# A slab convolution, x added by accumulating DMAs and 18 evicted channels, in an eight-core depthwise block kernel

## The chip, the cores and the metric

One Trainium2 chip, all 8 cores. The time is device microseconds of the slowest core. Each core runs the same program on its own share of the data; there is no traffic between cores. Half of the batch (16 images) and a quarter of the channels (32 of 128) fall to each core.

## The reference

The input x has shape (32, 128, 32, 32), all in float32.

```
xn  = group_norm(x), 32 groups of 4 channels, eps 1e-5, no affine part
x3  = depthwise 3x3(xn) + b3;  x5 = depthwise 5x5(xn) + b5;  x7 = depthwise 7x7(xn) + b7
g   = mean over the pixels of (w_pw . concat(x3, x5, x7) + b_pw)      # one row of 128 per image
h   = mish(g @ w_a1.T + b_a1);   weights = softmax(h @ w_a2.T + b_a2)  # three numbers per image
out = x + weights[0]*x3 + weights[1]*x5 + weights[2]*x7
```

The three weights of an image need the means of all 128 channels, so each core must read all of x for its 16 images (8.4 MB) to get them, though it convolves only its own 32 channels. The means of the convolutions are not taken from their outputs: they follow from sums over edges, corners and the whole of x (here "features") multiplied by sums of taps ("reach").

## The kernel before

**The convolution.** TensorE does the three depthwise convolutions of a channel together. A channel's normalised pixels lie in `xT` with 4 rows by 32 columns on the 128 partitions and (8 blocks of rows, 16 images) along the free axis. A block of 4 output rows takes input of its own block and of the blocks above and below, so `convolve(c)` makes three matmuls into one PSUM bank: `own` (12 slots of 32 columns, 384 columns), `up` (192) and `dn` (192), 768 columns in all (L1001). The band matrices, with 24 slots per channel, come from memory in 8 loads of 4 channels (`load_bands`, L314), in a ring of three.

**Getting the input in place.** x of the core's own channels is loaded twice before the convolution: as rows for the statistics (`load_x(0)`, L328) and as pixels in the layout of the matmul (`load_pixels`, L319). The mean and scale of each channel and image are spread over the partitions by matmuls with ones (`spread_over`, L942), and DVE adds and multiplies them onto the pixels (`centre` L672, `normalise` L677), 4 channels at a time. x is loaded a third time, whole, as `xres` (L355), to be the residual.

**Order of the work.** Everything is ordered by hand, one program per engine, with semaphores. SP issues nearly all loads and stores, in order: x of quarter 0, constants, pixels, bands 0, pixels, bands 1, x of quarters 1 to 3 with bands between (bands 3 and later wait for the convolution to have freed a slot of the ring). DVE and ACT take the statistics (L624, L400, L407), POOL sums strips of x (L535 to L556), and `gate_steps` puts the small matmuls of the means and the gate between the matmuls of channels 11 to 22. ACT evicts channels 0 to 21 with three instructions each (L420, L422), for which 6 PSUM banks are in turn; a channel waits for the bank of the channel six before it.

**The end.** Once the weights `wt` are there (L829), 12 units of 1 to 4 channels are mixed: ACT scales the 3x3 part (L432, L438), DVE adds the 5x5 and 7x7 parts onto x (`add_five` L846, `add_seven` L854), POOL adds the 3x3 part (L614; the last unit on DVE, L862), and SP stores the unit (L362). Channels 22 to 31 are mixed from PSUM.

```python
for u in range(len(UNITS)):
    add_five(u)
    if u:
        add_seven(u - 1)
add_seven(len(UNITS) - 1)
```

Of the kernel before, what the change touches and what calls it, by code (L numbers as in the profile page):

```python
# [7 lines left out]
B, C, H, W = 32, 128, 32, 32  # L8
PIX = H * W
P = 128  # L10
# [5 lines left out]
TAP0 = (0, 9, 34)  # L16
PAD = 3
NH = 32
# [21 lines left out]
OUT_SLOTS = [(0, 0), (1, 0), (1, 1), (0, 1), (2, 0), (2, 1), (2, 2), (2, 3), (0, 2), (1, 2), (1, 3), (0, 3)]  # L40
UP_SLOTS = [OUT_SLOTS[s] for s in (0, 1, 2, 4, 5, 6)]
DN_SLOTS = [OUT_SLOTS[s] for s in (5, 6, 7, 9, 10, 11)]
BAND_SLOTS = [(0, k, r) for k, r in OUT_SLOTS] + [(-1, k, r) for k, r in UP_SLOTS] + [(1, k, r) for k, r in DN_SLOTS]
NS = len(BAND_SLOTS)
TW = NS * W
N0 = len(OUT_SLOTS) * W

QUAD = 4
QUADS = OC // QUAD
# [3 lines left out]
EVICTED = 22  # L53
# [4 lines left out]
DVE_ALL = (11,)  # L58

POOL_DONE = {u: n + 1 for n, u in enumerate(u for u in range(len(UNITS)) if u not in DVE_ALL)}  # L60
XPITCH = (BLK + 1) * BC
XLEN = OC * XPITCH + BC

Y_CHANS = 8
# [6 lines left out]
RW = NF + 1  # L71


BAND_RING = 3
CONV_BANKS = 6
# [3 lines left out]
SCALE_BANKS, REACH_BANKS = (2, STAT_BANK), (0, 1)  # L79
MEAN_BANK = GATE_BANK  # L80


def _constants():
    ident = np.eye(P, dtype=np.float32)
    same = np.arange(P)[:, None] // GROUP == np.arange(P)[None, :] // GROUP
    group_mean = same.astype(np.float32) / GROUP


    tap_sel = np.zeros((TAPS, NK, RW), np.float32)
# [8 lines left out]
    lane_sum = np.zeros((P, (2 * NQ - 1) * OC), np.float32)  # L98
    lane_sum[np.arange(P), (NQ - 1) * OC + np.arange(P) % OC] = 1
    bq_mask = (np.arange(P)[:, None] // OC == np.arange(NBQ)[None, :]).astype(np.float32)  # L100
    return {"ident": ident, "group_mean": group_mean, "tap_sel": tap_sel.reshape(TAPS, -1), "bq_mask": bq_mask,
            "lane_sum": lane_sum}


def _band_taps(octet):


    lo, hi = REACHED[octet]
    at = np.full((ROWS * OCT_W, hi - lo, NS), TAPS)
# [12 lines left out]
def build(nc, t):
# [3 lines left out]
    with ExitStack() as ctx:  # L126
# [8 lines left out]
        x_pix = sb("x_pix_sb", [P, OC, BLK * BC])  # L135
        xT = sb("xT", [P, XLEN])
        t3 = sb("t3", [P, OC - EVICTED, P])

        bands = sb("bands", [P, BAND_RING * QUAD, W, NS])

        ident = sb("ident_sb", [P, P])
        group_mean = sb("group_mean_sb", [P, P])
        lane_sum = sb("lane_sum_sb", [P, (2 * NQ - 1) * OC])
        bq_mask = sb("bq_mask_sb", [P, NBQ])
        tap_sel = sb("tap_sel_sb", [TAPS, NK * RW])
        w_taps = sb("w_taps_sb", [TAPS, NQ, P])
# [11 lines left out]
        bn6 = sb("bn6", [P, NJ, 2, 6])  # L158
# [25 lines left out]
        b_weighted = sb("b_weighted", [P, NK, OC])  # L184
# [4 lines left out]
        def x_slot(q):  # L189
# [3 lines left out]
        xres = stage[:, 1, :, :].rearrange("p j x -> p (j x)").rearrange("p (c x) -> p c x", x=P)  # L193

        y_places = [stage[:, 0, :, :].rearrange("p j x -> p (j x)"), x_pix[:, :, :].rearrange("p c x -> p (c x)"),
                    stage[:, 2, :, :].rearrange("p j x -> p (j x)")]

        def y_outer(first, n):

            place, at = divmod(first, Y_CHANS)  # L200
            return y_places[place][:, 2 * P * at:2 * P * (at + n)].rearrange("p (c x) -> p c x", x=2 * P)

        def y_seven(first, n):
            place, at = divmod(first, Y_CHANS)
            at += 2 * Y_CHANS
            return y_places[place][:, P * at:P * (at + n)].rearrange("p (c x) -> p c x", x=P)

        def three_weighed(first, n):

            if first < EVICTED:  # L210
                return y_outer(first, n)[:, :, 0:P]
            return t3[:, first - EVICTED:first - EVICTED + n, :]

        xdata = xT[:, BC:XLEN].rearrange("p (c k b) -> p c k b", k=BLK + 1, b=BC)

        def set_size(g):
            return SETS[g].stop - SETS[g].start
# [6 lines left out]
        def conv_bank(c):  # L224
            return (c + 4) % CONV_BANKS
# [869 lines left out]
```

## Time and profile before

| | us |
|---|---|
| median of 2 runs | 96.55 (96.07 to 97.03) |
| the profiled execution, its own time | 95.67 |
| its span on the slowest core (core 5) | 93.9 |
| spans of the 8 cores | 88.9 to 93.9 |
| PE busy, DVE, ACT, POOL | 65.8, 60.4, 42.3, 45.3 |
| moved by DMA | 20.40 MB |

The profiled execution is 1.77 us longer than its span; the median is 0.88 us above the profiled one. PE is TensorE, PEld its weight loads, DVE VectorE, ACT ScalarE, POOL GpSimd, SP the engine that issues DMAs. A float32 matmul stands in the trace as two records, so a channel of the convolution is six of them.

### The profile page before, as it was taken

The page shows a single profiled execution, that of the slowest core. Times are in us where ns is not written, and L with a number is a line of the kernel's source. Part 1 is how long each engine was busy: PE and PEld are TensorE (multiplying, and loading weights), DVE is VectorE, ACT ScalarE, POOL GpSimd, SP SyncE. Part 2 cuts the span into 40 slices and gives each one's busy share as a digit, 9 for nine tenths or more (in the row PEclk, how much of TensorE's full clock was granted, in tenths as well). Part 3 has the DMA queues.
Part 4 walks back from the last instruction along what each step waited for, and adds up shares of the span by engine and source line. Part 5 has one row for each costly group of instructions (what it writes and reads, how often), then busy time and mean ns, then how long its engine had stood idle before and what let it go on. Part 6 is the DMA issues. An engine that isn't in the chain of part 4 may idle for free.

```text
span 93.9 us, 1104 instructions; the slowest of 8 cores (88.9 to 93.9 us)
## 1 busy us (share of the span) xinstructions
PE 65.8 (70%) x272; PEld 50.0 (53%) x272; DVE 60.4 (64%) x129; ACT 42.3 (45%) x120; POOL 45.3 (48%) x83
## 2 busy tenths in 40 slices
PE   0008927505999869999978589199999999994000
PEld 0008916005777557688846456279776877772000
DVE  3736677330347999998344099996041559999990
ACT  6992000000306627075599999806133469542000
POOL 4000093990130000979599881966000286995780
PEclk9999996555559999999999999985555999999965
DMA  2899927898999999998999973989670002232363
GB/s 47 227 305 238 314 67 128 216 351 308 303 266 214 233 374 359 358 318 273 248 274 333 359 197 103 267 346 384 176 187 17 0 0 112 112 134 90 119 217 115
DMA packets 10928, 20.40 MB, mean 217 GB/s; under 512 B 1924, under 2 KB 7511, under 8 KB 10666
## 3 DMA queue, kind: packets, MB, share of 16 engines
q1 hardware_dynamic: 10922, 20.33, 71.3%
q14 instruction: 4, 0.03, 0.1%
q8 instruction: 2, 0.03, 0.1%
HBM read 18.23 MB, written 2.10 MB: 216 GB/s over the span
## 4 chain that ended last, share of the span: by engine, by line
DMA 27%; DVE 26%; PE 19%; SPq 18%; issue 4%; POOL 2%; ACT 1%; DVEq 0%; ACTq 0%; POOLq 0%
PE ps L1001 14%; DMA x_pix_sb<-x_pix_dram 13%; DMA stage<-x_rows_dram 13%; DVE stage L854 8%; SPq L335 8%; DVE stage L846 6%; SPq L314 5%; DVE bn L624 5%; DVE xT L677 2%; DVE x_pix_sb L672 2%; PE ps L902 2%; SPq L328 1%; SPq L332 1%; SPq L326 1%; PE ps L921 1%
## 5 line engine op out<-in xcount | busy, mean ns | idle before, releaser
L1001 PE MATMUL ps<-bands,xT 128*128 128x192 f32 (+1 forms) x192 | 50.0, 413 | 3.6 <-ACT x_pix_sb L422 2.3
L1001 PEld LDWEIGHTS ps<-bands,xT 128*128 128x128 f32 x192 | 35.2, 204 | 14.5 <-issue 5.0
L624 DVE BATCH_NORM_STATS2 bn<-stage 128x6 f32<-128x512 f32 x26 | 16.2, 679 | 8.6 <-DMA stage<-x_rows_dram 8.6
L535 POOL TENSOR_TENSOR strips<-stage 128x144 f32<-128x144 f32 (+2 forms) x10 | 4.1, 427 | 22.8 <-DMA stage<-x_rows_dram 22.8
L420 ACT ACTIVATE stage<-ps,b_own_sb 128x128 f32<-128x128 f32 x28 | 8.7, 364 | 7.0 <-PE ps L1001 7.0
L1010 PE MATMUL ps<-ones_sb 128*128 128x128 f32 x22 | 4.5, 394 | 7.5 <-DMA stage<-x_rows_dram 7.5
L677 DVE TENSOR_TENSOR xT<-x_pix_sb,ps 128x512 f32<-128x512 f32 x8 | 5.5, 686 | 5.6 <-PE ps L942 5.3
L539 POOL TENSOR_TENSOR strips<-stage 128x192 f32<-128x192 f32 (+2 forms) x12 | 7.2, 618 | 2.4 <-DMA stage<-x_rows_dram 2.4
L1010 PEld LDWEIGHTS ps<-ones_sb 128*128 128x128 f32 x22 | 4.3, 306 | 7.4 <-issue 7.4
L376 ACT ACTIVATE reach<-ps 128x450 f32<-128x450 f32 x1 | 0.5, 547 | 16.9 <-PE ps L912 16.9
L548 POOL TENSOR_TENSOR strips<-strips 128x192 f32<-128x192 f32 (+3 forms) x12 | 7.7, 640 | 0.9
L672 DVE TENSOR_TENSOR x_pix_sb<-x_pix_sb,ps 128x512 f32<-128x512 f32 x8 | 5.4, 681 | 3.8 <-DMA x_pix_sb<-x_pix_dram 1.9
L438 ACT ACTIVATE t<-ps,bmix,wt 128x128 f32<-128x128 f32 x10 | 4.1, 456 | 4.2 <-PE ps L1001 3.3
L563 POOL TENSOR_TENSOR prod<-feats,reach 128x588 f32<-128x588 f32 x3 | 4.0, 1330 | 4.2 <-ACT reach L378 4.1
L614 POOL TENSOR_TENSOR stage<-stage 128x512 f32<-128x512 f32 (+1 forms) x4 | 4.9, 1229 | 2.1 <-DVE stage L854 1.1
L510 POOL TENSOR_TENSOR scale<-var_eps,minus_half 128x4 f32<-128x4 f32 (+1 forms) x3 | 4.3, 1431 | 2.4 <-DVE var_eps L650 2.4
L371 ACT ACTIVATE bands<-ones_sb 128x3072 f32<-128x3072 f32 x2 | 5.4, 2745 | 0.0
L912 PE MATMUL ps<-tap_sel_sb,w_taps_sb 83*128 83x150 f32 x8 | 2.4, 476 | 4.3 <-DMA bq_mask_sb<-bq_mask_dram 4.3
L601 POOL TENSOR_TENSOR b_weighted<-b_own_sb,wt 128x30 f32<-128x30 f32 x1 | 0.7, 736 | 9.5 <-DVE wt L829 9.5
L422 ACT ACTIVATE stage<-ps,b_own_sb 128x128 f32<-128x128 f32 x14 | 5.2, 369 | 0.0
L912 PEld LDWEIGHTS ps<-tap_sel_sb,w_taps_sb 83*128 83x128 f32 x8 | 2.0, 329 | 5.8 <-DMA bq_mask_sb<-bq_mask_dram 5.8
L420 ACT ACTIVATE x_pix_sb<-ps,b_own_sb 128x128 f32<-128x128 f32 x16 | 5.0, 376 | 0.0
(88 smaller groups left out, 92.4 us busy)
## 6 DMA issues: line engine op xcount, KB each, us to landing
stage<-x_rows_dram SPq DMA_DIRECT2D x14, 512.0 KB, 12.8
bands<-bands_dram SPq DMA_DIRECT2D x16, 168.0 KB, 6.2
bands<-bands_dram SPq DMA_DIRECT2D x16, 132.0 KB, 8.7
stage<-x_tiles_dram SPq DMA_DIRECT2D x1, 2048.0 KB, 11.0
x_pix_sb<-x_pix_dram SPq DMA_DIRECT2D x1, 1536.0 KB, 12.6
out_dram<-stage SPq DMA_DIRECT2D x5, 256.0 KB, 2.1
stage<-x_rows_dram SPq DMA_DIRECT2D x4, 256.0 KB, 10.8
out_dram<-stage SPq DMA_DIRECT2D x5, 128.0 KB, 1.7
```

Of the source, the lines that this page charges most:

```text
L335: sp.dma_start(flat(dst), t[name][:, :]).then_inc(consts_in, 16)
L371: nc.scalar.activation(bands[:, slot * QUAD:(slot + 1) * QUAD, :, :].rearrange("p c w s -> p (c w s)"), ones[:, 0:1].broadcast_to((P, QUAD ...
L420: nc.scalar.activation(places[:, k, :, :, :], slots[:, 0:3:2, rows, :], ACT.Identity, bias=b_own[:, k, c:c + 1])
L539: nc.gpsimd.tensor_tensor(strips[:, js, 1, 3 * g:3 * g + 3, :], cols[:, :, :, 0:H // 2], cols[:, :, :, H // 2:H], ALU.add).then_inc(strip_ ...
L548: nc.gpsimd.tensor_tensor(lines[:, :, :, 0:n], lines[:, :, :, 0:n], lines[:, :, :, n:2 * n], ALU.add).then_inc(strip_step[q], 1)
L624: last = nc.vector.bn_stats(bn6[:, j, half, :], x_slot(q)[:, j, half * 512:half * 512 + 512])
L672: nc.vector.tensor_tensor(pixels(quad), pixels(quad), per_image(MEAN_BANK, quad), ALU.add).then_inc(centred, 1)
L677: nc.vector.tensor_tensor(xdata[:, quad * QUAD:(quad + 1) * QUAD, 0:BLK, :], pixels(quad), per_image(SCALE_BANKS[int(quad * QUAD >= PIX_PA ...
L846: nc.vector.scalar_tensor_tensor(own, five, wt[:, 1:2], own, ALU.mult, ALU.add).then_inc(five_added, 1)
L854: nc.vector.scalar_tensor_tensor(own, seven, wt[:, 2:3], own, ALU.mult, ALU.add).then_inc(mixed, 1)
L1001: ins = nc.tensor.matmul(dst, xT[:, x_at:x_at + P], rhs, start=(n == 0), stop=(n == 2))
L1010: nc.tensor.matmul(ps[:, SCALE_BANKS[0], 0:P], ones[:, :], ones[:, :], start=True, stop=True)
```

## The change

- **Convolution in slabs.** A channel's pixels are cut into windows of 4 rows that begin every 4 rows, in two parities that are 2 rows apart. A pair of output rows then needs only its window and a neighbour, and four matmuls do a channel, of 192, 192, 128 and 128 columns: 640 in all. The bands have 10 slots instead of 24 and are loaded for 8 channels at a time (4 loads).
- **No pixels from memory.** x of the own channels is loaded once, one octet of channels (all 16 images) per row block. DVE normalises it as rows with the mean and scale as scalars per partition (`normalise`), TensorE transposes the windows into PSUM (`turn`: 18 transposes of 128x128 for each of octets 0 and 1, 9 for each of octets 2 and 3) and ACT and DVE copy them to `xT` (`place`). The other parity of octets 2 and 3 is made by two DMAs inside the SBUF each (`shift`). Octet 0 has a set of statistics of its own, so it does not wait for the others.
- **Constants** come in three packs of 128 partitions. The taps are spread to lanes on ACT; `reaches` now makes 7 matmuls instead of 4.
- **Evictions.** Channels 0 to 17 are evicted, 384 columns in one instruction without bias; 4 banks are in turn. Channels 18 to 31 stay in 8 banks and are mixed from there; channels 26 to 31 wait for an earlier unit to be mixed.
- **The end.** ACT writes weight times 3x3 part plus bias to `mix` for each channel by itself, DVE adds the 5x5 and 7x7 parts to `mix`, one right behind the other, and POOL issues DMAs that add `mix` to the output in memory (24 channels), which SP had filled with x by a memory-to-memory DMA. Units 0 and 7 are mixed onto x in the SBUF, unit 8 (channels 30, 31) takes all three parts on DVE. POOL computes nothing here.
- **Warm-ups.** 18 instead of 11 matmuls at the start, which no longer wait for x.

The core of the diff:

```diff
-UNITS = [(0, 4), (4, 4), (22, 2), (8, 4), (24, 2), (12, 4), (16, 4), (20, 2), (26, 2), (28, 2), (30, 1), (31, 1)]
+EVICTED = 18
+UNITS = [(0, 4), (4, 4), (14, 4), (18, 4), (22, 2), (8, 6), (24, 4), (28, 2), (30, 2)]
+WEIGH_ORDER = (1, 2, 3, 4, 5, 0, 6, 8, 7)
+FROM_X = (0, 7)
+WHOLE = 8
...
 @block.sync
-load_x(0)
...
+load_x(0, range(1))
+sp.dma_start(packs["pack_b"][:, :], t["pack_b"][:, :]).then_inc(consts_in, 16)
+load_x(0, range(1, 2))
+sp.dma_start(x_slot(0)[:, 2:NJ, :], t["x_rows"][0, 2:NJ, :, :].rearrange("j p x -> p j x")).then_inc(x_in[0][NJ - 1], 16)
+load_bands(0)
+load_x(1)
+load_x(2)
+load_bands(1)
+load_x(3)
+sp.dma_start(packs["pack_g"][:, :], t["pack_g"][:, :]).then_inc(gate_in, 16)
+load_bands(2)
+shift(2)
+load_bands(3)
...
+sp.dma_start(t["out"][:, KEPT_FROM:OC - KEPT_FROM, :],
+             t["x_tiles"][:, KEPT_FROM:OC - KEPT_FROM, :]).then_inc(out_filled, 16)
 @block.scalar
+def evict(c):
+    act.wait_ge(conv_done, c + 1)
+    nc.scalar.copy(y_place(c, 1), ps[:, conv_bank(c), 0:N0]).then_inc(evicted, 1)
...
+    for c in range(first, first + n):
+        last = nc.scalar.activation(mix[...], y3..., ACT.Identity, bias=bmix[:, c:c + 1], scale=wt[:, 0:1])
 @block.gpsimd
+pool.wait_ge(out_filled, 16)
+for u in DMA_ADDED:
+    first, n = UNITS[u]
+    pool.wait_ge(mixed, u + 1)
+    nc.gpsimd.dma_start(t["out"][:, first:first + n, :], mix[:, first:first + n, :],
+                        accum_op=ALU.add).then_inc(accumulated, 16)
 @block.vector
+def normalise(octet):
+    nc.vector.tensor_scalar(xn[:, octet % XN_SLOTS, PAD * W:PAD * W + PIX], x_slot(0)[:, octet, :],
+                            neg_mean[:, 0, octet:octet + 1], scale[:, 0, octet:octet + 1],
+                            ALU.add, ALU.mult).then_inc(normed, 1)
...
+    add_values(u, 1).then_inc(five_added, 1)
+    dve.wait_ge(five_added, u + 1)
+    add_values(u, 2).then_inc(mixed, 1)
 @block.tensor
+for n, (parity, m) in enumerate(windows_of(octet)[g]):
+    at = (2 * m + parity) * PAIR * W
+    last = nc.tensor.matmul(ps[:, bank, n * P:(n + 1) * P], xn[:, octet % XN_SLOTS, at:at + WIN], ident[:, :],
+                            start=True, stop=True, is_transpose=True)
...
+steps = ((0, 1, slice(1, 6, 2), MIDDLE_SECOND), (1, 0, slice(0, 6, 2), FIRST_MIDDLE),
+         (0, 0, slice(1, 6, 4), FIRST), (1, 1, slice(0, 5, 4), SECOND))
+for n, (parity, m, places, slots) in enumerate(steps):
+    ins = nc.tensor.matmul(pairs[:, :, places, :], xT[:, c, parity, m * BC:m * BC + P], rhs, start=(n == 0), stop=(n == 3))
```

TensorE's order of the small work between the matmuls of the channels is, after the change: the statistics of octets 1 to 3 in channels 0 and 1, the transposes of octet 1 in channels 3 to 5, of octet 2 in 7 to 9, of octet 3 in 11 to 13, the statistics of the other quarters in 10 to 13, the means gathered in 14 and 15, the hidden layer in 15, the logits after the first matmul of channel 17. ACT copies the first transposes and evicts; among its evictions stand the sums and squares of four row blocks.

## Rows read from the trace of the kernel before

**Rows 1.** The page: busy tenths, granted clock and DMA in 40 slices of 2.35 us.
```profile
PE   0008927505999869999978589199999999994000
PEclk9999996555559999999999999985555999999965
DMA  2899927898999999998999973989670002232363
GB/s 47 227 305 238 314 67 128 216 351 308 303 266 214 233 374 359 358 318 273 248 274 333 359 197 103 267 346 384 176 187 17 0 0 112 112 134 90 119 217 115
```
**Rows 2.** The chain that ended last, in order of time: start, us, what.
```profile
16.13 12.60 DMA x_pix_sb<-x_pix_dram
...
41.83 12.36 DMA stage<-x_rows_dram
...
62.10 0.22 PE ps L893 x2
...
69.20 3.50 PE ps L1001 x8
...
73.04 0.24 PE ps L937 x2
...
77.90 0.66 DVE stage L854
...
90.94 0.58 DVE stage L862
```
**Rows 3.** Timeline of the opening: start, us, engine, line, operation, count, idle before.
```profile
5.80 3.70 SPq L335 DMA_DIRECT2D w_taps_sb<-w_taps_dram  x1
6.15 2.50 DVE L624 BATCH_NORM_STATS2 bn<-stage 128x6 f32<-128x512 f32 x4 [2.08 <-DMA stage<-x_rows_dram]
7.47 4.51 PE L1010 MATMUL ps<-ones_sb 128*128 128x128 f32 x22 [7.47 <-DMA stage<-x_rows_dram]
...
13.06 0.21 DVE L630 BATCH_NORM_AGGREGATE stat<-bn 128x2 f32<-128x12 f32 x1
...
16.10 1.03 POOL L510 TENSOR_TENSOR scale<-var_eps,minus_half 128x4 f32<-128x4 f32 x1 [1.63 <-DVE var_eps L650]
...
22.08 2.37 PE L912 MATMUL ps<-tap_sel_sb,w_taps_sb 83*128 83x150 f32 x8 [4.27 <-DMA bq_mask_sb<-bq_mask_dram]
...
25.95 4.26 PE L1001 MATMUL ps<-bands,xT 128*128 128x384 f32 x13
```
**Rows 4.** L1001 alone by stretch: us, PE busy, PEld busy, clock, DMA share, GB/s.
```profile
25.50:28.50 3.00, 2.55 (x7) 2.22 (x8) 0.53 1.05 275
...
46.00:49.00 3.00, 2.33 (x10) 1.66 (x11) 1.00 0.89 244
...
73.00:85.50 12.50, 12.31 (x54) 9.19 (x54) 1.00 0.22 82
```
**Rows 5.** Timeline from the last rows of x to the mixing.
```profile
58.30 1.64 POOL L539 TENSOR_TENSOR strips<-stage 128x192 f32<-128x192 f32 x2 [2.39 <-DMA stage<-x_rows_dram]
...
74.08 0.23 DVE L829 TENSOR_SCALAR wt<-sm 128x3 f32<-128x3 f32 x1
...
76.58 0.81 ACT L438 ACTIVATE t<-ps,bmix,wt 128x128 f32<-128x128 f32 x2 [0.90 <-POOL bmix L606]
...
77.82 0.74 DVE L854 SCALAR_TENSOR_TENSOR stage<-stage,wt 128x512 f32<-128x512 f32 x1
...
80.84 1.21 DVE L846 SCALAR_TENSOR_TENSOR stage<-x_pix_sb,wt,stage 128x512 f32<-128x512 f32 x1
81.47 1.71 POOL L614 TENSOR_TENSOR stage<-stage,x_pix_sb 128x512 f32<-128x512 f32 x1
```
**Rows 6.** Groups by form: mean ns of one behind the busy time.
```profile
L846 DVE SCALAR_TENSOR_TENSOR stage<-ps,wt,stage 128x256 f32<-128x256 f32 x4 | 1.9, 476 | 1.0 <-ACT t L438 1.0
...
L376 ACT ACTIVATE reach<-ps 128x450 f32<-128x450 f32 x1 | 0.5, 547 | 16.9 <-PE ps L912 16.9
```
**Rows 7.** DMA issues: count, KB each, median us from issue to landing.
```profile
out_dram<-stage SPq DMA_DIRECT2D x5, 128.0 KB, 1.7
```

More of the change, by code:

```diff
@@ L426, in weigh @@
             def weigh(u):
                 first, n = UNITS[u]
+                act.wait_ge(bias_mixed, BMIX)
+                if u == WHOLE:
+                    act.wait_ge(x_kept_in, 32)
+                    for i in range(n):
+                        own = x_at(u)[:, i, :]
+                        last = nc.scalar.activation(own, own, ACT.Identity, bias=bmix[:, first + i:first + i + 1])
+                    last.then_inc(weighed, 1)
+                    return
                 if first < EVICTED:
-                    act.wait_ge(evicted, (first + n) // 2)
@@ L431, in weigh @@
[L431 to L432 removed]
+                    act.wait_ge(evicted, first + n)
                 else:
                     act.wait_ge(conv_done, first + n)
[L435 to L439 removed]
@@ L743, in _ @@
+            nc.vector.memset(bands[:, 0, :, :].rearrange("p w x -> p (w x)"), 0.0).then_inc(bands_zeroed[0], 1)
+            row_stats(0, 0)
+            aggregate(0, range(1))
             deviations(0)
-            spread_out(0, neg_mean[:, 0, :], slice(0, OC))
             variances(0)
-            dve.wait_ge(spread_banks, 1)
-            centre(0)
-            dve.wait_ge(scale_ready[0], 1)
-            for part, chans in enumerate(SCALE_PARTS):
-                spread_out(1, scale[:, 0, :], chans)
@@ new lines, in _ @@
+            row_stats(2, 1)
+            place(1, 3)
+            normalise(2)
+            product_sums(0)
+            row_stats(2, 2)
+            normalise(3)
+            row_stats(2, 3)
+            aggregate(2, range(NJ))
+            row_stats(3, 1)
+            row_stats(3, 2)
+            deviations(2)
+            row_stats(3, 3)
+            aggregate(3, range(1, NJ))
+            row_strips(3, slice(0, NJ))
+            variances(2)
+            column_strips(3, slice(0, NJ))
+            product_sums(1)
@@ L904, in gather_means, with turn_free @@
                 if q == LAST_Q:
                     last.then_inc(gate_pe, 1)
-            def reaches():
-                pe.wait_ge(consts_in, 16 * len(const_small))
-                for q in range(NQ):
-                    out = ps[:, REACH_BANKS[q // 3], q % 3 * NK * RW:(q % 3 + 1) * NK * RW]
-                    last = nc.tensor.matmul(out, w_taps[:, q, :], tap_sel[:, :], start=True, stop=True)
-                last.then_inc(reach_ready, 1)
+            def turn_free(item):
+                if item >= 2:
+                    pe.wait_ge(placed[item % 2], item // 2)
@@ new lines, in reaches @@
+            def reaches(part):
+                pe.wait_ge(consts_in, 16)
+                pe.wait_ge(taps_spread, 2)
+                if REACH_BANKS[part] in REACH_BANKS[:part]:
+                    pe.wait_ge(reach_copied, REACH_BANKS.index(REACH_BANKS[part]) + 1)
+                columns = REACH_PARTS[part]
+                for n, i in enumerate(range(NREACH)[columns]):
+                    out = ps[:, REACH_BANKS[part], n * NK * RW:(n + 1) * NK * RW]
+                    last = nc.tensor.matmul(out, lane_taps[:, i, :], tap_sel[:, :], start=True, stop=True)
+                last.then_inc(reached, 1)
@@ L1012, in _ @@
+            pe.wait_ge(first_in, 16)
             group_means(0)
+            nc.tensor.matmul(ps[:, 0, 0:P], ones[:, :], ones[:, :], start=True, stop=True)
             group_vars(0)
+            reaches(0)
             pe.wait_ge(zeroed, 4)
-            spread_over(0, 1, MEAN_BANK, slice(0, OC))
-            reaches()
-            for part, chans in enumerate(SCALE_PARTS):
-                spread_over(1, 2 + part, SCALE_BANKS[part], chans)
+            for g in range(NG):
+                turn(0, g)
```

1090 lines of the change are left out of this document (630 added, 460 removed).

## The prediction, made blind

> **What bounds the kernel now.** I read the page's slices first [rows 1]. They show three regimes. Until about 58 us the DMA engines are at 0.7 to 0.9 of their time and move about 270 GB/s, while PE is idle or waits in between and falls to the lower clock twice. From 64 to 73 us DMA is slack and PE runs at the lower clock. From 74 us PE is busy until 85.5, and DMA does little.
>
> The chain of waits says the same by name [rows 2]: 12.60 us for the pixels, then 12.36 us for rows of x, then PE, then from 74.3 us an unbroken row of DVE mixing up to 91.5. The timeline of the opening gives the start of the convolution, 25.95 us [rows 3]; the same view later gives the landing of the last rows of x, 58.3 us (POOL starts there, released by that DMA), and the weights, ready at 74.3 [rows 5]. So the last rows of x set the weights, 16.0 us later, and the weights set the mixing, 17.2 us of DVE; the last store and the end of the program take 2.4 us more, to 93.9. So the parts to follow are bytes ahead of the last row of x, the start of the convolution, PE's work, and the mixing.
>
> **Bytes.** Up to slice 25 the page's rates add up to 15.05 MB in 58.7 us [rows 1], 265 GB/s counted from 2 us. In the slices from 11.7 to 18.8 us the rate falls to 67, 128 and 216: SP sits in the issue of the constants, 3.70 us for one of 83 partitions [rows 3]. Without these three slices the rate is 283 GB/s. The change takes out 2.1 MB of pixels and 2.9 MB of bands, and moves the residual behind x. What now stands ahead of the last row of x: 8.39 MB of x, 1.02 MB of bands (2 of 4), 0.40 MB of packs: 9.81 MB. At 265 to 283 GB/s it lands at 36.7 to 39.0 us, 19 to 21 us earlier. I take 38.5. With the 16.0 us that follow today, the weights would be ready at 54.5. SP's 26 issues up to there wait only for bands that are zeroed at the start. The shift DMAs, the fill of the output (1.6 MB, read and written) and the last bands go behind x, where [rows 1] shows room.
>
> **The opening.** x's first block has landed at 6.15 us today, and its statistics take 2.50 / 2 = 1.25 us [rows 3]. From the aggregate to the scale it takes 17.13 - 13.06 = 4.1 us (matmuls, three small DVE steps, POOL's power). That puts scale 0 at 11.5. `normalise` of 1024 elements is bound from above by two operations of 512 at 0.74 [rows 5], 1.5, and from below by half of it; I take 0.9, nearer the lower end because it has one input tensor instead of two, so 12.4. Then 18 transposes. A transpose is one or two records of 128 columns; the warm-ups took 4.51/22 = 0.205 us a record [rows 3], so 0.2 to 0.4 each; at one record 3.7, at two 7.4; I take 0.2, because the transposes only move data, so 16.1. The three first `reaches` lie beside the scale; the other four, at 2.37/4 = 0.59 each [rows 3], stand ahead of channel 0: 2.4 less what overlaps nothing, so **channel 0 starts at 18.5**, between 15.5 (full clock) and 22.3 (two records). The last copy of a group to `xT`, some 0.7 like DVE's operation of the same 512 elements, is hidden by the reaches. Bands 0 are 2.8 MB into the stream, 12.7 us, hidden.
>
> **PE's work from there.** Nine channels took 12.31 us at the full clock in 54 records [rows 4]: 1.37 us a channel, 0.89 ns a column and record. 640 instead of 768 columns give 1.14. Against it stands the weight load, eight instead of six a channel: two records of 8 columns with their own weights took 0.22 [rows 2], so a record does not go below 0.11, just under the 0.114 of 128 columns. The bounds are 1.14 (columns only) and 1.37 (a record of 128 costs one of 192, 0.171). I take 1.19; 32 channels make 38.1. At the lower clock 1920 columns took 3.50 us [rows 2], 1.82 ns, twice as much. Today channel 0 starts at 0.53 [rows 4] and PE is at full clock from slice 12 on, 28.2 us [rows 1], 2.3 us behind its first matmul at 25.95; the same lag, taken as 2.6 because a slice is coarse, costs 1.3 of lost work. Transposes of octets 1 to 3: 36, at 0.114 (one record) to 0.23 (two), 4.1 to 8.3; I take 0.17, 6.1. Small matmuls: three sets of statistics (8 records each), hidden weights 8, gathering 14, hidden layer 6, logits 4: 56 records at 0.11, 6.2.
>
> 18.5 + 38.1 + 1.3 + 6.1 + 6.2 = **70.2** if PE never waits. It has four banks to run ahead of ACT's evictions; an eviction of 384 columns is bound from above by 0.547 for 450 [rows 6], so ACT's 18 evictions take under 9.8 of the 35 us that they spread over, and 12 copies of 512 about 7.5; the rest is room for four sums and four squares of 1024 elements. The waits that can show are the first normalised octet 1 in channel 3, the third quarter's statistics in 12 and 13 and the means in 14 and 15. By the schedule PE reaches the gathering at about 48 and the last row's data (38.5) needs DVE's remaining statistics, strips and product sums, about 9 us. They meet; I give 1.0 for waits: 71.2.
>
> **The end.** The logits are after channel 17's first matmul; 14.75 channels remain, 17.5 us, and the weights come 1.0 us behind the logits (73.28 to 74.31) [rows 2, 5]. DVE has for a unit of four channels 0.66 + 0.74 = 1.40 (512 elements, the second behind the first) [rows 2, 5], and for a pair from PSUM 0.9 at 0.476 each less an overlap [rows 6]. Five units of four, three pairs, the unit of six (2.0), the two additions of 3x3 parts (1.1) and the last pair's third part (0.6) make 7.0 + 2.7 + 2.0 + 1.1 + 0.6 = 13.4, with 0.6 for the bias 14.0. Today such an operation is 0.74 alone and 1.21 beside POOL's addition [rows 5]; POOL adds nothing now, and that is where the mixing gets cheaper. ACT has 32 channels, two in 0.81 [rows 5]: 13.0. Both are shorter than PE's 16.5. So the end is PE's: channels 30 and 31 done at 71.2, then the last pair on DVE, 0.9 + 0.6, and the store with the end, 2.4 as today: **span 75.1**. With the 1.77 of the profiled run 76.9; the median stood 0.88 above it: **77.5**.
>
> A second reading comes out close: weights by the x path 54.5, plus 16.5, 1.5 and 2.4, is 74.9. PE and DMA are within a microsecond of each other, so neither alone gives much more.
>
> The accumulating DMAs have no row. The last one, unit 6, can be issued some 2 us before PE's last matmul, so it has 2 + 1.5 + 2.4 = 6 us of cover. A store of 128 KB takes 1.7 [rows 7]; from below the cost is nothing, from above, if reading and adding makes it three times a store of twice the size, 10 us, which would add 4. I take nothing.
>
> **A rule about the clock.** The rows say that after a stretch at 0.53 PE needed some 2.3 us of convolution to be at full clock [rows 1, 4], and that it stayed at 5 tenths from 63.4 to 72.8 with PE in use [rows 1]. The change puts 18 transposes ahead of channel 0 and 36 among channels 3 to 13. The Trainium skill, "TensorE: Matmul & The Clock Gate", Part 4 (PE-mode transpose), says that transposes do not count as PE being busy for the clock; the trace has none, so no row bears on it. It says too, in its Terms, that the transpose mode is four times faster for float32, which would favour the one-record price.
>
> **The rivals.**
>
> - *Weights late.* DMA moves only the page's mean of 217 GB/s: 9.81 MB end at 47.2, weights at 63.2, then 0.6 for the bias, ACT's 13.0, behind its last scaling DVE's two last pairs (0.9 + 0.45 + 1.5) and 2.4: 82.1, and 84.7 in the median. For it: 8 cores read at once, and the rates fall to 214 in places [rows 1]. Against it: those are where SP waits for a slot of the ring. Chance 0.18, 82 to 87.
> - *Matmuls of 128 columns cost 192 and transposes two records*: 5.8 + 2.2 more, 85.5. Against it the 0.11 [rows 2]. Chance 0.10.
> - *All small terms fall well*: start at 15.5, 1.14 a channel, one record each: 3.0 + 1.6 + 2.0 less, which is 70.9; further down the x path holds, and DVE's own 14.0. Chance 0.14, 68 to 72.
> - *Slower than before, by the clock.* Mixed with transposes, PE stays at the lower clock from channel 0 to 13: 14 x 1.19 + 6.1 + 3 = 25.8 us of work done twice as slowly, 103. It decides from 19 us of such work on. For it: [rows 1] shows 9 us in a row at 5 tenths with PE busy. Against it: there PE had stood idle just before (slice 25 is at 1 tenth), and from 46 to 49 us, with 2.33 of 3.00 us used, the clock was 1.00 [rows 4]. Chance 0.04; a partial fall, 84 to 94, 0.08.
> - *It does not speed the end*: PE's remaining work hides DVE's gain. That is inside my forecast, which counts none of it.
>
> **How the numbers follow.** Forecast 77.5, own range 72 to 82, chance 0.46. 68 to 72: 0.14; 82 to 87: 0.28 from two rivals; above 87: 0.12. From 71 to 87 leaves out 0.2. Within 2% is about what a measurement of this kernel can tell from no change; faster by over 2% is everything below 94.6: 0.94; same 0.02; slower 0.04.
>
> **What would show it.** Right: channel 0's first matmul near 18.5; 9 channels in 10.7 us at clock 1.00; the last row of x landed before 40; weights near 54; PE without gaps over 1 us from there to 71; DVE's 512-element additions at 0.74 or less. Wrong: records of 128 columns at 0.17; the clock at 0.5 among channels 3 to 13; PE waiting for evictions or for `normed`; stores or accumulating DMAs that end more than 4 us behind DVE.

## The result, and the profile after

| | before | after |
|---|---|---|
| median | 95.65 (94.3 to 99.93, 10 runs) | 75.83 (74.84 to 77.06, 11 runs) |
| ratio, 95% interval | | 0.7915 [0.7865, 0.7966] |
| profiled execution | 95.67 | 75.23 |
| its span (spans of the cores) | 93.9 (88.9 to 93.9) | 73.4 (71.2 to 73.4) |
| moved by DMA, MB | 20.40 | 16.48 |

The kernel is 20.9% faster. 77.5 was predicted, so the total is off by 1.7 us. The steps are off by much more, in both directions, and the rows below show where. Where an experiment has no ratio, too few of its runs were free of a slower state of the chip; it is read from single cores, and its median decides nothing.

The page of after, the same four rows as [rows 1], in slices of 1.835 us:

```profile
PE   4999958969989899789699999999999999930000
PEclk9999999999999999999999999999999999999555
DMA  0798999999999999999999958959853079999960
GB/s 3 268 189 251 296 333 298 310 350 319 317 335 357 341 319 324 324 298 370 260 158 193 246 211 184 200 161 174 161 170 121 0 47 161 156 246 156 198 160 20
```

PE is at 9 tenths or more in most slices up to 64.9 us (5 tenths in one, 6 in two, never less behind the first until it ends), and its granted clock does not fall while it works. The DMA engines are at 8 or 9 tenths from slice 3 to slice 23. Then comes something that [rows 1] has no match for: in five slices in a row, 34 to 38, the DMA engines are at 9 tenths and move only 156 to 246 GB/s, and behind slice 36 PE does nothing.

Between the two profiles channel 0 starts 11.4 us earlier (14.6 for 26.0), the last rows of x are there 24.4 earlier (33.9 for 58.3), the weights 25.0 (49.3 for 74.3), PE's last matmul 20.6 (64.9 for 85.5) and the end 20.5. No run took back the slabs or the single load of x by itself, so what each of them is worth is read from the rows and was not measured alone.

The timeline of the opening answers to [rows 3]:

```profile
1.04 6.93 PE L1256 MATMUL ps<-ones_sb 128*128 128x128 f32 x36 [1.04 <-POOL ones_sb L646]
...
4.01 1.43 DVE L800 BATCH_NORM_STATS2 bn<-stage 128x6 f32<-128x512 f32 x2 [0.47 <-DMA stage<-x_rows_dram]
5.48 0.21 DVE L807 BATCH_NORM_AGGREGATE stat<-bn 128x2 f32<-128x12 f32 x1
7.80 0.28 PE L1068 MATMUL ps<-stat,pack_a_sb 128*128 128x1 f32 x2
...
9.71 0.57 POOL L656 TENSOR_TENSOR scale<-var_eps,minus_half 128x1 f32<-128x1 f32 x1 [6.00 <-DVE var_eps L831]
...
10.41 0.81 DVE L842 TENSOR_SCALAR xn<-stage,neg_mean,scale 128x1024 f32<-128x1024 f32 x1 [0.86 <-POOL scale L656]
...
11.37 2.15 PE L1123 MATMUL ps<-pack_b_sb,xn 128*128 128x128 f32 x18 [1.14 <-DVE xn L842]
...
13.37 1.19 PE L1109 MATMUL ps<-pack_b_sb,lane_taps 96*128 96x150 f32 x8
...
14.57 1.35 PE L1247 MATMUL ps<-bands,xT 128*128 128x192 f32 x8
```

Channel 0 starts at 14.57 instead of 25.95. A transpose is one record and takes 2.15 / 18 = 0.12 us; the four reaches, eight records, take 1.19 where [rows 3] had 2.37 for eight at the lower clock. The statistics were ready at 5.69 and their first matmul ran at 7.80: it stands behind the warm-ups in PE's order.

The chain of waits answers to [rows 2] (start, us, what):

```profile
15.04 18.80 DMA stage<-x_rows_dram
33.84 0.02 issue
33.86 1.29 DVE bn L800 x2
...
48.28 7.71 PE ps L1247 x54
...
56.43 4.07 ACT stage L554 x11
...
62.17 0.76 DVE stage L1018
...
66.18 0.35 DVE stage L1034
66.53 0.26 DVEq L182
```

The last rows of x are there at 33.86. Until then the chain is DVE's zeroing of a band slot, up to 3.6 us, then SP's issues and that one DMA. DVE's last statistics and sums follow, to 40.4, and from there it is PE; 54 records of the convolution stand in 7.71 us: 0.143 a record, 1.142 us for the eight records of a channel. The chain ends in ACT and DVE, 6.6 us before the span does.

Busy time of L1247 alone, by stretch, in the columns of [rows 4]:

```profile
14.50:48.20 33.70, 24.09 (x138) 19.90 (x138) 1.00 0.98 282
48.20:65.00 16.80, 16.72 (x118) 16.53 (x118) 1.00 0.70 131
```

All of PE's work in the first stretch was 31.04 of 33.70 us, so it waited 2.7 us there, in pieces of under 1.2; behind the gate (the small matmuls that end in the weights, done at 48.2) it did not wait at all.

The timeline of the end answers to [rows 5]:

```profile
49.10 0.23 DVE L1002 TENSOR_SCALAR wt<-sm 128x3 f32<-128x3 f32 x1
...
50.10 1.53 DVE L1018 SCALAR_TENSOR_TENSOR stage<-y_own,wt,stage 128x512 f32<-128x512 f32 x2
...
51.96 3.08 DVE L1018 SCALAR_TENSOR_TENSOR stage<-y_own,wt,stage 128x512 f32<-128x512 f32 x4 [0.33 <-ACT stage L554]
...
57.77 4.68 POOL L789 DMA_DIRECT2D out_dram<-stage  x5 [13.86 <-DMA out_dram<-x_tiles_dram]
...
64.00 0.86 POOL L789 DMA_DIRECT2D out_dram<-stage  x1 [1.55 <-DVE stage L1018]
...
66.18 0.61 DVE L1034 SCALAR_TENSOR_TENSOR stage<-ps,wt,stage 128x128 f32<-128x128 f32 x2
```

And the page's DMA issues (KB each, us to landing), where a store of 128 KB took 1.7 before [rows 7]:

```profile
out_dram<-x_tiles_dram SPq DMA_DIRECT2D x1, 1536.0 KB, 13.3
...
out_dram<-stage POOLq DMA_DIRECT2D x4, 256.0 KB, 7.3
...
xT<-xT SPq DMA_DIRECT2D x2, 288.0 KB, 4.6
```

The weights are there at 49.33, PE ends at 64.93, DVE at 66.79, and the span at 73.4: 6.6 us pass behind the last instruction of any engine that computes. Before, it was 2.4. The first two instructions of the mixing, up to 51.6, are unit 0's, which stays in the SBUF. Unit 1, the first that POOL adds, was mixed by 53.5 (two of the four instructions from 51.96), and POOL could issue it only at 57.77, when the fill had landed.

### The profile page after: what moved, and what is told of

Read it like the earlier page. It is cut to its first block, busy times and chain, and to the rows that moved or that the text cites. A ratio compares the mean times of both kernels' runs of the same rounds, so it can differ in the third digit from the quotient of the medians.

```text
span 73.4 us, 1341 instructions; the slowest of 8 cores (71.2 to 73.4 us)
## 1 busy us (share of the span) xinstructions
PE 60.0 (82%) x426; PEld 56.4 (77%) x426; DVE 49.9 (68%) x112; ACT 44.2 (60%) x114; POOL 36.2 (49%) x66
## 2 busy tenths in 40 slices
DMA packets 7622, 16.48 MB, mean 225 GB/s; under 512 B 832, under 2 KB 3392, under 8 KB 7488
## 3 DMA queue, kind: packets, MB, share of 16 engines
q1 hardware_dynamic: 6608, 14.71, 71.2%
## 4 chain that ended last, share of the span: by engine, by line
DMA 26%; PE 21%; DVE 17%; SPq 15%; ACT 7%; issue 4%; DVEq 1%; ACTq 0%
DMA stage<-x_rows_dram 26%; PE ps L1247 18%; SPq L450 8%; ACT stage L554 7%; SPq L432 7%; DVE stage L1018 5%; DVE bn L800 3%; DVE bands L917 3%; DVE feats L857 2%; DVE sums L883 1%; DVE feats L866 1%; PE ps L1087 1%; PE ps L1090 1%; PE ps L1076 1%; DVE stage L1034 0%
## 5 line engine op out<-in xcount | busy, mean ns | idle before, releaser
L1247 PE MATMUL ps<-bands,xT 128*128 128x192 f32 (+1 forms) x256 | 40.8, 306 | 0.0
L1247 PEld LDWEIGHTS ps<-bands,xT 128*128 128x128 f32 x256 | 36.4, 189 | 0.5 <-DVE xT L417 0.2
L800 DVE BATCH_NORM_STATS2 bn<-stage 128x6 f32<-128x512 f32 x24 | 15.5, 682 | 3.6 <-DMA stage<-x_rows_dram 3.5
L789 POOL DMA_DIRECT2D out_dram<-stage x6 | 5.5, 1244 | 15.5 <-DMA out_dram<-x_tiles_dram 13.9
L1123 PE MATMUL ps<-pack_b_sb,xn 128*128 128x128 f32 x54 | 8.0, 275 | 2.3 <-DVE xn L842 1.4
L1123 PEld LDWEIGHTS ps<-pack_b_sb,xn 128*128 128x128 f32 x54 | 6.2, 140 | 3.2 <-issue 2.7
L417 ACT COPY xT<-ps 128x512 f32<-128x512 f32 (+2 forms) x12 | 6.0, 497 | 2.7 <-PE ps L1123 2.7
L535 ACT COPY y_own<-ps 128x384 f32<-128x384 f32 x12 | 5.7, 473 | 1.9 <-PE ps L1247 1.9
L685 POOL TENSOR_TENSOR strips<-strips 128x384 f32<-128x384 f32 (+2 forms) x9 | 6.1, 678 | 0.7
L1018 DVE SCALAR_TENSOR_TENSOR stage<-ps,wt,stage 128x256 f32<-128x256 f32 (+1 forms) x10 | 5.9, 590 | 0.8 <-ACT stage L554 0.6
L554 ACT ACTIVATE stage<-y_own,bmix,wt 128x128 f32<-128x128 f32 x12 | 4.8, 483 | 0.5 <-DVE bmix L1008 0.5
L676 POOL TENSOR_TENSOR strips<-stage 128x192 f32<-128x192 f32 x6 | 5.0, 854 | 0.0
L672 POOL TENSOR_TENSOR strips<-stage 128x192 f32<-128x192 f32 x6 | 3.4, 590 | 2.6 <-DMA stage<-x_rows_dram 2.6
## 6 DMA issues: line engine op xcount, KB each, us to landing
out_dram<-x_tiles_dram SPq DMA_DIRECT2D x1, 1536.0 KB, 13.3
stage<-x_rows_dram SPq DMA_DIRECT2D x4, 256.0 KB, 11.1
bands<-bands_dram SPq DMA_DIRECT2D x8, 110.0 KB, 11.1
```

Source lines behind the costliest of these rows:

```text
L417: copy(dst, src).then_inc(done, 1)
L535: nc.scalar.copy(y_place(c, 1), ps[:, conv_bank(c), 0:N0]).then_inc(evicted, 1)
L554: last = nc.scalar.activation(mix[:, c, :].rearrange("p (h x) -> p h x", h=2)[:, ::-1, :], y3.rearrange("p (h x) -> p h x", h=2), ACT.Iden ...
L685: nc.gpsimd.tensor_tensor(lines[:, :, :, 0:n], lines[:, :, :, 0:n], lines[:, :, :, n:2 * n], ALU.add).then_inc(strip_step[q], 1)
L789: nc.gpsimd.dma_start(t["out"][:, first:first + n, :], mix[:, first:first + n, :], accum_op=ALU.add).then_inc(accumulated, 16)
L800: last = nc.vector.bn_stats(bn6[:, q, j, half, :], x_slot(q)[:, j, half * 512:half * 512 + 512])
```

## The experiments

Ratios are to the kernel before, run on the same chip; a difference of 0.01 in a ratio is 0.96 us. Differences are to the change, 75.83 us in the median and 0.7915 in the ratio.

**The mixed channels stored instead of added, POOL's queue.** This leaves x out of 24 channels of the output.

```diff
 nc.gpsimd.dma_start(t["out"][:, first:first + n, :], mix[:, first:first + n, :],
-                    accum_op=ALU.add).then_inc(accumulated, 16)
+                    ).then_inc(accumulated, 16)
```

> The six DMAs that GpSimd issues store the mixed channels plainly instead of adding them onto the output; so x is left out of 24 channels of the output, and nothing else changes. Theory A (reading and adding in memory is what makes the last transfers slow, 8.1 us median to landing against 1.7 for a store before): the time between VectorE's last instruction (66.8) and the end of the span (73.4) falls from 6.6 us to about 3, and the whole to about 72.3. Rival B (it is the way by GpSimd, with a fixed price per DMA, not the adding): the time stays within 1 us of 75.8.

72.0 us, ratio 0.7516 [0.7402, 0.7631]. The page's issues and the last of the timeline:

```profile
out_dram<-stage POOLq DMA_DIRECT2D x4, 256.0 KB, 2.7
```

```profile
64.59 0.54 POOL L789 DMA_DIRECT2D out_dram<-stage  x1 [1.85 <-DVE stage L1017]
...
66.79 0.61 DVE L1033 SCALAR_TENSOR_TENSOR stage<-ps,wt,stage 128x128 f32<-128x128 f32 x2
```

DVE ends at 67.40 and the span at 69.5, 2.1 us later, near the 2.4 before the change. The last DMA of POOL is even issued later than in after, at 64.59 against 64.00. So 0.040 of the ratio, 3.8 us, is the price of adding (2.2 to 5.4 by the two intervals): 256 KB land in 2.7 us when stored and in 7.3 when added, the same bytes from the same queue, and an issue costs POOL 0.54 instead of 0.86.

**The same stores from SP.** POOL's loop is moved to SP behind the fill, still without x.

```diff
+sp.wait_ge(mixed, u + 1)
+sp.dma_start(t["out"][:, first:first + n, :], mix[:, first:first + n, :]).then_inc(accumulated, 16)
```

> As the run before, x left out of 24 channels of the output, but SP issues the plain stores, and GpSimd issues no DMA. Theory A: same time as with plain stores from GpSimd, about 72.3, tail 3 us or less. Rival B: only now does the tail shrink, and this run is over 1.5 us faster than the plain stores from GpSimd.

71.76 us, ratio 0.7503 [0.7450, 0.7556]: the same as from POOL. The queue that issues is not the cost; the addition is.

**The fill ahead of the shifts.**

```diff
 load_bands(2)
+sp.dma_start(t["out"][:, KEPT_FROM:OC - KEPT_FROM, :], t["x_tiles"][...]).then_inc(out_filled, 16)
 shift(2)
 load_bands(3)
```

> The memory-to-memory DMA that fills the output with x is issued before the shifts instead of behind them, about 10 us earlier; nothing is left out. GpSimd then need not wait until 57.8 for it. Theory A1 (the accumulating DMAs are late because five of them queue behind the fill and are issued from 57.8 to 62.5): the first is issued near 53.5, the last lands in 5 us or less, and the time falls by 1 to 2.5 us. Rival (the latency of the last one alone counts, whatever went before): same within 0.7 us. Rival 2: the fill now takes DMA time from the shifts and the bands of octet 2, channel 16 waits, and the kernel is slower by over 1 us.

80.59 us, ratio 0.842 [0.830, 0.854]: 4.8 us slower than after. From the timeline:

```profile
36.20 7.68 SPq L432 DMA_DIRECT2D bands<-bands_dram  x4
...
50.36 2.85 PE L1247 MATMUL ps<-bands,xT 128*128 128x192 f32 x10 [4.03 <-DMA xT<-xT]
```

And L1247 alone behind that wait, in the columns of [rows 4]:

```profile
50.30:53.00 2.70, 2.64 (x10) 2.37 (x10) 0.56 1.10 193
53.00:56.00 3.00, 2.13 (x8) 1.92 (x8) 0.50 0.41 79
56.00:60.00 4.00, 4.00 (x25) 4.00 (x25) 0.82 0.00 0
```

The accumulating DMAs did land sooner (4.9 us for 256 KB), but the four shift DMAs beside the fill landed in 10.9 us (288 KB) and 12.6 (256 KB) instead of 4.6 and 5.7, channel 16 waited 4.03 us for them, and PE then ran at half its clock for nearly 6 us. Of the two places of the fill, the one behind the shifts is the better.

**The last accumulated unit kept in the SBUF, the first one accumulated.**

```diff
-FROM_X = (0, 7)
+FROM_X = (6, 7)
```

> Unit 6 (channels 24 to 27) is mixed onto x in the SBUF and stored by SP, and unit 0 (channels 0 to 3) is added by an accumulating DMA in its place, so the last accumulating DMA is unit 5's, about 1.7 us earlier. Nothing is left out. Theory A (the last accumulating DMA sets the end): the span falls by 1.5 to 3 us, to a total of 73 to 74.3. Rival (the stores behind it are as slow because the DMA engines are busy, and ACT's order now delays VectorE's start by 1.6 us): no change or up to 1 us slower.

79.03 us in the median (76.88 to 80.53), no ratio. On core 1, whose span is the shortest, POOL's last issue is at 62.71, DVE ends at 68.56, 1.8 us later than in after, and the span at 71.5, 2.9 behind DVE. The tail did shorten, from 6.6 to 2.9. Against it, DVE began to mix only at 52.88, after a wait of 1.76 for ACT's scaling of unit 0, and the x of unit 6 is added in the last stretch, 0.69. No gain is shown; the swap is inconclusive.

**No warm-ups, and nine.** `WARM_UPS = 0`, `WARM_UPS = 9`.

> No warm-up matmuls at the start (18 in the changed kernel). Theory A (the warm-ups pay for the clock: the opening would otherwise run at 1.2 GHz until the convolution has been going for some 2 us): the first statistics matmul starts at about 5.8 instead of 7.8 us, but transposes take 0.2 instead of 0.12 us each and the first two channels twice as long; channel 0 starts at 14 to 16 and the total is between 1 us faster and 2 us slower, depending on where the wait for the x rows falls. Rival (the warm-ups only delay the first statistics, by 2 us, and PE sets the time from there): 1.5 to 2 us faster.

> 9 warm-up matmuls instead of 18, so that they end near 4.5 us, before the first statistics are there. Theory A: the clock is full in the opening all the same or falls back before the transposes; at best channel 0 starts 2 us earlier and the total falls by up to 1.5 us. Rival (the rows of x, landed at 34 us, hold the gate): no change within 0.7 us.

Without them: 76.18 us, ratio 0.8096 [0.8011, 0.8182]. The first matmul of the statistics runs at 5.88 instead of 7.80, but the 18 transposes take 4.07 us instead of 2.15 (3.0 to 4.1 on the eight cores), the reaches 1.56 instead of 1.19, and channel 0 starts at 15.60. It starts at the full rate all the same, eight records in 1.28:

```profile
15.60 1.28 PE L1247 MATMUL ps<-bands,xT 128*128 128x192 f32 x8
```

With nine warm-ups: 76.53, ratio 0.8089 [0.7953, 0.8225]. On its slowest core the first rows of x came 2.6 us later than in the profile of after, PE was idle from 5.25 to 8.37, and the windows (all engines' busy times, then the clock) show what followed:

```profile
8.30:12.30 4.00, 3.74 (x16) 3.12 (x16) 1.35 (x6) 0.90 (x3) 0.57 (x1) 0.59 0.98 293
12.30:16.00 3.70, 3.59 (x18) 3.62 (x19) 2.45 (x4) 1.56 (x3) 2.53 (x4) 0.52 0.99 301
16.00:20.00 4.00, 3.40 (x26) 3.20 (x24) 3.22 (x11) 3.25 (x10) 2.99 (x9) 1.00 1.02 337
```

So 18 warm-ups are worth 1.7 us against none by the ratio (0.4 to 3.0 by the intervals), but only 0.4 by the medians, 76.18 against 75.83. Without them `normalise` of octet 0 begins 1.0 us earlier (9.38 instead of 10.41) and the way from there to channel 0 is 2.1 us longer, which leaves 1.0, between the two. The gain is small, and its size is not settled. Nor do 18 warm-ups hold the rate everywhere: in the profiled execution of after the transposes took 2.15 or 2.16 us on six cores, but 4.08 on core 2 and 3.82 on core 5.

**2.1 MB more ahead of quarter 1.** x of quarter 3 is loaded twice.

```diff
+for j in range(NJ):
+    sp.dma_start(x_slot(3)[:, j, :], t["x_rows"][3, j, :, :]).then_inc(again_in, 16)
 load_x(1)
```

> Four blocks of x (2.1 MB) are loaded once more, ahead of quarter 1, into the place where quarter 3 comes later: the bytes that the change took out for the pixels. Theory A (DMA bytes ahead of the last rows and PE are within a microsecond of each other, so bytes count again at once): the last rows land 6.7 us later (2.1 MB at 311 GB/s), near 40.5, the weights near 55, the total 5 to 6.5 us longer, about 81. Rival (PE alone sets the time and DMA has slack): under 2 us longer.

82.65 us, ratio 0.877 [0.8677, 0.8862]: 6.8 us in the medians, 8.2 by the ratio. 2.1 MB at the 308 GB/s of this stretch are 6.8 us. On core 1 the last step of the weights begins at 56.21 instead of 49.10. But the first loss is an earlier one:

```profile
23.40 0.69 DVE L804 BATCH_NORM_STATS2 bn<-stage 128x6 f32<-128x512 f32 x1 [4.83 <-DMA stage<-x_rows_dram]
...
25.32 0.81 DVE L846 TENSOR_SCALAR xn<-stage,neg_mean,scale 128x1024 f32<-128x1024 f32 x1 [0.32 <-POOL scale L660]
26.18 0.72 PEld L1127 LDWEIGHTS ps<-pack_b_sb,xn 128*128 128x128 f32 x4 [5.19 <-DVE xn L846]
26.18 1.12 PE L1127 MATMUL ps<-pack_b_sb,xn 128*128 128x128 f32 x4 [4.89 <-DVE xn L846]
```

The statistics of quarter 1 stand in DVE's order ahead of the normalisation of octet 1, which after does at 19.69. DVE waits for x, and PE behind it: PE works 3.29 us between 18 and 26 where after works 7.45. So a delay of x is paid here at once, by an order in one engine's program. Whether it costs more by that is not shown: the last rows of x come later by the same bytes, PE's order has the gate ahead of 14.75 channels, and a wait there would put the end off as much.

**2.28 us more of convolution, late or early.** Two channels are convolved twice, each with its four matmuls repeated.

```diff
-for n, (parity, m, places, slots) in enumerate(steps):
+for n, (parity, m, places, slots) in enumerate(steps if c not in (20, 21) else steps + steps):
```

> Channels 20 and 21 are convolved twice in a row, behind the weights: 2.28 us more of TensorE. Theory A (TensorE sets the end of the mixing): VectorE's last instruction comes 2 to 2.3 us later, near 69, and the total is 1.5 to 2.3 us longer. Rival (ScalarE's scaling sets it, with units 1 to 6 back to back, and TensorE has slack): under 1 us longer.

> Channels 9 and 10 are convolved twice in a row, ahead of the weights: 2.28 us more of TensorE. Theory A (ahead of the gate TensorE and the arrival of x are within a microsecond of each other, TensorE a little behind): weights 1.5 to 2.3 us later, near 51.3, total 1.5 to 2.3 us longer. Rival (the last rows of x and the features on VectorE set the weights, TensorE has slack): weights and total under 1 us later, though the channels behind are pushed to the end and give part of it back there.

Channels 20 and 21: 77.52 us, ratio 0.8156 [0.8065, 0.8246], which is 1.7 us by the medians and 2.3 by the ratios. PE's stretch behind the gate has 16 records more and takes 2.24 us more than in after (18.96 against 16.72), to 67.97:

```profile
49.01 18.96 PE L1248 MATMUL ps<-bands,xT 128*128 128x192 f32 x134
```

DVE ends 1.9 us behind it, as in after. Work added behind the gate comes out whole. Channels 9 and 10: 78.1 us, ratio 0.8053 [0.7971, 0.8135], 2.3 us by the medians and 1.3 by the ratios. The weights came 1.06 us later on core 3 (49.94 against 48.88), and 0.5 to 2.7 later over the eight cores, on seven of them less than 2.28: ahead of the gate PE's gaps can take part of it. The two places can't be told apart by the total times.

**GpSimd's additions out of the kernel before.** The output then lacks most of the 3x3 part.

```diff
-own = xres[:, first:first + n, :]
+own = xres[:, first:first + n, 0:1]
```

> The kernel before, with GpSimd's addition of the 3x3 part cut to one of 128 columns a channel, so that the output lacks most of the 3x3 part; nothing else changes. Theory A (in the kernel before, VectorE's additions are slowed by GpSimd's, 1.21 beside it against 0.74 alone, and this is a part of what the change gained): VectorE's mixing takes about 13 to 14 us instead of 17.2, until TensorE's end at 85.5 and the last units behind it bind, and the total falls by 2 to 3 us. Rival (TensorE's last channels or ScalarE set the end): under 1 us.

93.8 us (90.36 to 95.73), no ratio, beside 96.36 for before: unclear in the time. The timeline of core 0 is clear in the mechanism:

```profile
76.73 0.75 DVE L846 SCALAR_TENSOR_TENSOR stage<-x_pix_sb,wt,stage 128x512 f32<-128x512 f32 x1
...
78.18 0.74 DVE L854 SCALAR_TENSOR_TENSOR stage<-x_pix_sb,wt,stage 128x512 f32<-128x512 f32 x1
78.84 0.75 DVE L846 SCALAR_TENSOR_TENSOR stage<-x_pix_sb,wt,stage 128x512 f32<-128x512 f32 x1
```

The form that took 1.21 beside POOL's addition in [rows 5] takes 0.75 when POOL adds one column of 128. From the weights to DVE's last instruction it is 13.4 us (core 0) where it was 17.2 in before (core 5). The Trainium skill, "SBUF — State Buffer", Who interferes with whom, says that a DVE instruction with two inputs in the SBUF contends with a GpSimd instruction that reads the SBUF; the trace agrees, 1.21 against 0.75.

**One more unit on x.** Unit 6 is mixed onto x in the SBUF as well, so five units are accumulated (20 channels, the fill 1280 KB), and the last of them is unit 5.

```diff
-FROM_X = (0, 7)
+FROM_X = (0, 6, 7)
-KEPT_FROM = 4
+KEPT_FROM, KEPT_TO = 4, 24
```

> The changed kernel with unit 6 too mixed onto x in the SBUF and stored by SP, and unit 0 as it was: 12 channels of x are kept instead of 8, 20 are filled instead of 24, five accumulating DMAs instead of six, one more addition of 512 elements on VectorE. Nothing is left out. Theory A (the end is the last accumulating DMA, 1.7 us earlier now, or the last store behind VectorE, 0.7 us later): the span falls by 1 to 2.5 us and the total to 73.3 to 74.8. Rival (stores behind accumulating DMAs wait for them on the same DMA engines whatever their kind, as when unit 6 took unit 0's place): same within 0.7 us.

73.67 us (72.95 to 74.54, 6 runs), ratio 0.7615 [0.7565, 0.7665]: faster than the change by 3.8% in the ratio and 2.8% in the medians, the best kernel of this case that computes the whole output. Its timeline:

```profile
61.90 0.86 POOL L789 DMA_DIRECT2D out_dram<-stage  x1 [1.25 <-DVE stage L1018]
62.24 5.99 SPq L476 DMA_DIRECT2D out_dram<-stage  x4
67.25 0.61 DVE L1034 SCALAR_TENSOR_TENSOR stage<-ps,wt,stage 128x128 f32<-128x128 f32 x2
```

The last addition is issued 2.1 us earlier than in after and DVE ends 1.1 later; the span ends at 71.1, 3.2 us behind DVE. SP's stores of 128 KB land in 3.0 us where after's took 6.1. The transfers that add are on their way sooner, and all that follows them is stored plainly. This run changes both the order and the number of added channels (20 for 24), so it does not say which of the two gave the gain.

**Transposes alone at the start.** 28 transposes take the place of the warm-ups, with an identity that is loaded first.

```diff
-nc.tensor.matmul(ps[:, 0, 0:P], ones[:, :], ones[:, :], start=True, stop=True)
+nc.tensor.matmul(ps[:, 0, 0:P], ones[:, :], early[:, :], start=True, stop=True, is_transpose=True)
```

> No warm-up matmuls; instead, as soon as an identity matrix of its own (64 KB, loaded first by ScalarE) is there, near 3 us, 28 transposes of 128x128, which keep TensorE in use until near 8 us. Nothing of the result changes. Theory A (transposes do not count as work for the clock): as with no warm-ups, the 18 transposes of octet 0 take 4.07 us (0.22 each) and channel 0 starts at 15.6 or later. Rival (records of any kind count): they take 2.15 us (0.12 each), as with 18 warm-up matmuls, and channel 0 starts near 14.6. The total tells little here, under 1 us either way.

77.22 us, no ratio; the time says nothing, since the statistics wait behind the transposes until 11.12 and channel 0 starts at 17.73. Core 1's windows, of these transposes alone, in the columns of [rows 4]:

```profile
6.20:8.00 1.80, 1.80 (x9) 1.80 (x10) 1.00 0.97 294
8.00:10.00 2.00, 2.00 (x11) 2.00 (x10) 1.00 1.01 287
10.00:11.10 1.10, 1.10 (x12) 1.05 (x10) 1.00 0.98 309
```

A transpose takes 0.20 and 0.18 us, then 0.09: the engine doubled its rate with nothing in front but transposes. On all eight cores the first two records of the statistics, right behind, took 0.28 us, where without warm-ups they took 0.56. The real transposes, some 2 us of small matmuls and a wait of over 1 us later, take 2.16 for 18 on core 1 and on four other cores, and 3.46 to 3.58 on three; behind 18 warm-up matmuls the same fall is seen on two cores of after. The Trainium skill, "TensorE: Matmul & The Clock Gate", Part 4 (PE-mode transpose), says that transposes do not count as activity for the clock; these rows do not bear it out.

## Why the prediction was right in the total, and where it was wrong

Up to PE's last matmul every point in time came earlier than forecast; behind it the tail was longer. 75.1 - 6.3 + 4.6 = 73.4 is the span. That the total came within 1.7 us is luck: an error of 6.3 us and one of 4.6 stood against each other. The last step of the prediction's sum is off too, 76.9 + 0.88 is 77.8 and not 77.5.

| | predicted | measured |
|---|---|---|
| last rows of x | 38.5 | 33.9 |
| channel 0 | 18.5 | 14.6 |
| 32 channels | 38.1 + 1.3 | 36.5 (32 x 1.142) |
| the rest of PE | 6.1 + 6.2 + 1.0 | 13.8 |
| PE's last matmul | 71.2 | 64.9 |
| weights | 54.5 | 49.3 |
| DVE's last | 72.7 | 66.8 |
| span | 75.1 | 73.4 |

- **Accumulating DMAs at nothing: wrong, by 4.2 us.** The prediction gave the last one 6 us of cover and an upper bound of +4, and took nothing, although no row was near. The cover was smaller as well: the last one was issued 0.9 us before PE's last matmul ended, not 2. Storing instead of adding takes 3.8 us off, and the tail behind DVE falls from 6.6 to 2.1. It was also not one DMA that was late but all of them: they could not begin before the fill had landed at 57.8, POOL issued five of them from there to 62.5, and the plain stores beside them took 6 to 8 us. The list of what would show the prediction wrong had it: transfers that end more than 4 us behind DVE.
- **Channel 0 at 18.5: too late by 3.9.** Of it 1.2 is the scale (10.3 instead of 11.5), 1.5 the transposes at 0.12 and not 0.2, 1.2 the reaches at 1.19 and not 2.4. Both prices were rows of an engine at its low rate [rows 3]. The 18 warm-ups, which were named in the change and priced at nothing, made the rows of the high rate the right ones: without them the transposes took 4.07. A transpose came out at half of a float32 matmul of the same columns, which is two records, and not at a quarter. The 3.9 us were not worth 3.9 at the end, though. On cores 2 and 5 of the same execution channel 0 began only at 17.84 and 16.44, and PE's stretch behind the gate at 49.02 and 47.92, against 48.21 on core 1. A late start is mostly made up ahead of the gate, so the prediction's first sum, through PE alone from channel 0 on, is not what sets the gate; its second reading, from the last rows of x, is nearer.
- **The lag of 1.3 for the clock: did not occur.** It was taken from a convolution that began behind an idle PE; now the transposes and reaches stand in front, and channel 0 begins at the full rate with the warm-ups (1.35 for eight records) and without (1.28). The choice of one record for a transpose held.
- **The rest of PE's work: 13.8 for 13.3**, and here two errors cancel as well. 1.0 was given for waits and 2.7 came; the transposes and small matmuls fill, by subtraction, 11.1 where 12.3 was taken.
- **Bytes right, rate too low.** 9.8 MB were counted; the page has 9.6 MB in 18 slices, 33.0 us. Counted from 2 us that is 308 GB/s (the last rows were there at 33.9, by which 9.9 MB had moved), where 265 to 283 was taken. That was a mean over slices down to 214, in some of which SP waited for a slot of the ring, while rates over 350 stood in [rows 1] too. What part of the gain is the absence of such waits and what part the shape of the new loads was not tried.
- **1.19 a channel: 1.142.** The lower bound of the prediction, 640 columns at 0.89 ns, two records each, is met, and weight loads of 128 columns cost nothing in a full stream. 1.6 us.
- **The lag from x to the weights held in size**: 16.0 predicted, 15.5 measured. It was carried over from before and not worked out, and the path is another one, so this too is luck in part.
- **PE sets the end: held behind the gate.** 2.28 us added late came out as 1.7 to 2.3. The x path is as close to the end as the second reading said: 2.1 MB more of x cost 6.8 us or more, all of it.
- **DVE no longer beside POOL: held.** 0.75 for 512 elements, by after and by the kernel before with POOL's additions cut. It is not on the path, as was said; only the last 1.9 us of it are.
- **The rivals.** Weights late, the two-record prices and the clock at 0.5 among the channels did not occur. (The two-record rival was also summed too low: it left out the 3.7 us that the price adds in the opening.) "All small terms fall well", given 68 to 72 and 0.14, is what happened to each of its terms, and with plain stores, which leave out x, the time is 72.0. The range of 71 to 87 held the time because one term was missed on either side.

## What to carry to other kernels

Look at what is issued last and what kind of transfer it is: an output that is finished by a read-and-add must be on its way earlier than a plain store, and in the best run here one more of the last units was kept and stored. Price each small operation from rows at the rate at which the engine will then run, and if a change adds warm-ups say so in the sum. When a total is met, compare the steps: here errors of 6.3 and 4.6 us cancelled. And look at more than the slowest core: two others of the same execution show that a channel 0 that begins 2 to 3 us later costs 0.8 us or nothing at the gate.

## What the runs showed of the hardware that was not expected

- An accumulating DMA of 256 KB took 7.3 us to land and a plain one of the same bytes from the same queue 2.7; plain stores beside the adding ones took 6.1 (128 KB) against 1.7.
- Beside a memory-to-memory DMA of 1.5 MB, DMAs inside the SBUF took 10.9 and 12.6 us where they had taken 4.6 and 5.7.
- Behind one wait of 4.0 us PE, at a granted clock of 1.00 before it, was at 0.50 to 0.56 for nearly 6 us, though, with its small matmuls, it was busy for 5.64 of 5.70.
- Transposes alone raised PE's rate, 0.20 to 0.09 us each, at a granted clock that stood at 1.00 throughout. In the opening of after too the clock reads 1.00 while 14 warm-up records take 2.96 us, 0.21 each, up to 4 us, and 24 take 3.97 behind it, 0.17. So the granted clock alone does not tell the rate at the start; the mean of a record does.
